# Requesting the depthwise stage's first loads inside the linear stage, and normalising the linear stage's first image inside the modulation stage

**Profiler page.** The page is one execution under the profiler, slowest core; times in us unless marked ns, Lnnn a source line. Parts: engine busy times, 40 slices in busy tenths (PEclk is TensorE's granted clock), DMA queues, the critical chain, the costliest instruction groups (busy, mean ns, idle before and its releaser), DMA issues. The chain is left out here.

```text
span 5373.1 us, 93043 instructions
## 1 busy us (share of the span) xinstructions
PE 3023.5 (56%) x39604; PEld 2643.3 (49%) x39604; DVE 3301.6 (61%) x4084; ACT 1723.2 (32%) x3209; POOL 2852.9 (53%) x2614
## 2 busy tenths in 40 slices
PE   2873235669644466569644466579744563554333
PEld 2872135559533355469533365469633453543222
DVE  4357843575678755675688666666779655454333
ACT  1223424721333235522234246422333242240000
POOL 1000000365566655665565666665666766777776
PEclk9965655569767666759666676769666755665555
DMA  6541174568633575658523566659433657554333
GB/s 165 121 83 23 29 137 129 151 141 190 137 92 106 123 195 165 177 131 194 135 80 108 148 169 183 163 138 208 126 98 97 164 165 179 174 164 124 103 105 93
DMA packets 776762, 727.31 MB, mean 135 GB/s; under 512 B 575244, under 2 KB 677036, under 8 KB 771916
## 3 DMA queue, kind: packets, MB, share of 16 engines
q1 hardware_dynamic: 651931, 381.46, 30.9%
q0 software_dynamic: 124416, 339.90, 21.9%
HBM read 601.34 MB, written 136.73 MB: 137 GB/s over the span
## 5 line engine op out<-in xcount | busy, mean ns | idle before, releaser
L2146 POOL DMA_INDIRECT e_gb<-corner_table,e_idx x2592 | 2838.3, 1095 | 2500.8 <-DMA e_cws<-cw_all 1043.8
L2208 DVE TENSOR_TENSOR e_vw<-e_gb,e_pc 128x1024 f32<-128x1024 f32 x576 | 773.0, 1369 | 692.7 <-DMA e_gb<-corner_table,e_idx 671.8
L2174 PE MATMUL e_pv<-shifts,e_vw 128*128 128x128 f32 x2768 | 557.5, 373 | 390.8 <-DVE e_vw L2215 390.8
L2174 PEld LDWEIGHTS e_pv<-shifts,e_vw 128*128 128x128 f32 x2768 | 461.1, 195 | 424.6 <-DVE e_vw L2215 401.8
L488 PE MATMUL e_pw<-wk,e_vt 128*64 128x64 f32 (+1 forms) x2880 | 333.7, 290 | 447.2 <-DVE e_xr L2226 236.6
L488 PEld LDWEIGHTS e_pw<-wk,e_vt 128*64 128x64 f32 (+1 forms) x2880 | 287.1, 197 | 512.0 <-issue 269.8
L2184 ACT ACTIVATE e_vt<-e_pv 128x512 f32<-128x512 f32 x288 | 182.4, 633 | 791.8 <-PE e_pw L2174 783.3
L502 PE MATMUL b_p<-b_x,b_tt 100*100 100x96 f32 x4096 | 375.6, 251 | 2.0 <-ACT b_x L815 2.0
L502 PEld LDWEIGHTS b_p<-b_x,b_tt 100*100 100x100 f32 x4096 | 370.3, 169 | 2.4 <-issue 1.6
L489 PE MATMUL e_pw<-wk,e_vt 128*64 128x64 f32 (+1 forms) x2880 | 335.0, 291 | 0.0
L2215 DVE TENSOR_TENSOR e_vw<-e_vw 128x1152 f32<-128x1152 f32 x230 | 322.5, 1402 | 7.9
(11 more groups left out here) (310 smaller groups left out, 7125.6 us busy)
## 6 DMA issues: line engine op xcount, KB each, us to landing
e_gb<-corner_table,e_idx POOLq DMA_INDIRECT x2592
d_px<-x_halo SPq DMA_DIRECT2D x32, 1152.0 KB
corner_table<-f_xn SPq DMA_DIRECT2D x128, 288.0 KB
b_tt<-zl_copies SPq DMA_DIRECT2D x128, 273.0 KB
b_tt<-zl_copies SPq DMA_DIRECT2D x128, 195.0 KB
f_xall<-xpad SPq DMA_DIRECT2D x10, 2400.0 KB
x_halo<-d_xo SPq DMA_DIRECT2D x128, 144.0 KB
d_wd<-wd_rows SPq DMA_DIRECT2D x8, 1890.0 KB
```

The source lines that it names most:

```text
L2146: nc.gpsimd.indirect_dma_start(self.gb[k][:, 4 * q:4 * q + 4, :].rearrange("p a c -> p (a c)"), None, T.table[m], off)\
L2174: last = nc.tensor.matmul(dst, vw[:, a, 2 * q:2 * q + nq, :].rearrange("p k c -> p (k c)"), T.ident[:, :], start=(a == 0), stop=(a == n - ...
L2208: v.tensor_tensor(dst, self.gb[k][:, 4 * k0:4 * k1, :].rearrange("p (k a) c -> p k a c", a=4), bc(w, [128, k1 - k0, 4, C], 3), ALU.mult).t ...
```

**Starting point.**

- time, median of 3: 5363.71 us (5361.05 to 5369.22)
- the profiled execution's own time: 5375.03 us
- its span: 5373.1 us
- DVE busy: 3301.6 us (61%)
- PE busy: 3023.5 us (56%)
- POOL busy: 2852.9 us (53%)
- ACT busy: 1723.2 us (32%)
- DMA traffic: 727.31 MB, mean 135 GB/s
- granted TensorE clock, mean share of full speed: 0.675

**Computes.**

```python
x = x + L0(gn(x))   # focal modulation: three depthwise convolutions, gates, modulator, LayerNorm, projection
x = x + L1(gn(x))   # LayerNorm, fp8-quantised linear to a|b, relu(a) * b, fp8-quantised linear back
x = x + L2(gn(x))   # 7x7 depthwise circular convolutions and sigmoid gates, an 8-step scan in log space, projection
x = x + L3(gn(x))   # 3x3 deformable convolution: offsets, bilinear corner gathers, projection

# L1, row by row:
h = (x2 - mu) * rsqrt(var + eps) * ln_w + ln_b
ab = _fp8_linear(h, w1)
a, b = split(ab, 2, axis=-1)
out = _fp8_linear(relu(a) * b, w2)      # _fp8_linear quantises each row by its own maximum
```

**Modification.** Three loads move ahead, and one image's preparation.

- D's patches of its first image (`d_px`) and the load of its second image (`d_xs`) are requested from L's last step but one. The patches wait for L's last quantisation, and the image for the stores of L's images 0 to 2. In the last group's second part both stay where they were.
- L's first image is loaded in C one step sooner. Its group norm, LayerNorm statistics, LayerNorm and scaling (`normalise`, `square_h`, `std_h`, `rstd_h`, `layer_norm`, `h_scaled`) run within the last steps of C. Only `h_quantised` stays in L. These local functions become methods, with the same bodies.
- The SBUF tiles of L are laid out in another order with gaps, so that what is written early does not lie on what C or L still use.
- The weights in `STEPS` follow: 16 units go from L to C, so that the plan puts some tiles elsewhere.

```diff
 class StageC:
-    STEPS = [2, 8, 8, 4] + [8, 9, 12, 8] * (NI - 1) + [8, 1, 7, 6] + [6, 2, 1, 1]
+    STEPS = [2, 8, 8, 4] + [8, 9, 12, 8] * (NI - 1) + [8, 9, 7, 6] + [8, 2, 7, 1]
...
+        if k == 3:
+            self.after.load(sp, G, 0)
         if k == 4:
-            self.after.load(sp, G, 0)
             self.after.load(sp, G, 1)
... (ScalarE)
+        if k == NI and p == 1:
+            self.after.square_h(act, G, 0)
+        if k == NI and p == 2:
+            self.after.std_h(act, G, 0)
+        if k == NI + 1 and p == 0:
+            self.after.layer_norm(act, G, 0)
... (VectorE)
+        if k == NI and p == 1:
+            self.after.normalise(dve, link, G, 0)
+        if k == NI and p == 3:
+            self.after.rstd_h(dve, link, G, 0)
+        if k == NI + 1 and p == 2:
+            self.after.h_scaled(dve, link, G, 0)
...
 class StageL:
-    STEPS = [14, 16] + [14, 7, 10, 10, 10, 9, 8] * (NI - 1) + [14, 8, 6, 10, 10, 8, 12] + [1]
+    STEPS = [6, 8] + [14, 7, 10, 10, 10, 9, 8] * (NI - 1) + [14, 8, 6, 10, 10, 8, 12] + [1]
... (SyncE)
+        if k == len(self.STEPS) - 2:
+            sp.wait_ge(S.l_gq, 2 * NI * (G + 1))
+            self.after.patches(sp, G * NI, 0)
+            sp.wait_ge(out[0], 32 * (G + 1))
+            sp.wait_ge(out[1], 32 * G + 16)
+            self.after.load_x(sp, G * NI + 1, 1)
... (ScalarE)
         if k == 0:
             self.st.enter(act, G, 3)
             between()
-            square_h(0)
-            std_h(0)
         if k == 1:
-            layer_norm(0)
             h_out(0)
             between()
... (VectorE)
         if k == 0:
             self.st.enter(dve, G, 3)
-            normalise(0)
-        if k == 1:
-            rstd_h(0)
-            h_scaled(0)
             h_quantised(0)
...
 class StageD:
         if k == 1:
             self.st.enter(sp, P.G, P.stage)
-            load_x(1)
+            if P.first:
+                self.load_x(sp, P.base + 1, 1)
             for part in range(2):
                 dst = self.wd[:, C // 2 * part:C // 2 * (part + 1), :, :]
-                if part == 1:
-                    sp.wait_ge(S.n_out, 224 * (P.base + 1))
-                    patches(0)
+                if part == 1 and P.first:
+                    self.patches(sp, P.base, 0)
```

More of the change, by code:

```diff
@@ L1084, in __init__ @@
         S = self.S
+        self.eg = sb("eg", [128, J // 2, F])
+        self.hq = sb("hq", [128, J, 2, C], BF16)
+        self.ra = sb("ra", [128, 3, F])
+        sb("gap1", [128, 88])
+        self.s1, self.s2, self.rs, self.bs, self.sx2, self.am, self.fs, self.hm = \
+            [sb(n, [128, J]) for n in ("s1", "s2", "rs", "bs", "sx2", "am", "fs", "hm")]
+        sb("gap3", [128, 40])
+        self.g = sb("g", [128, J, F])
+        self.ht = sb("ht", [128, J, 128], BF16)
+        self.ot = sb("ot", [128, J, C])
+        self.gq = sb("gq", [128, J, F], BF16)
+        self.gt = sb("gt", [128, J, 2, 128], BF16)
+        self.so = sb("so", [128, 2, J])
+        sb("gap2", [128, 104])
         self.xn = sb("xn", [128, J, C])
         self.ex = sb("ex", [128, J, C])
[L1087 to L1097, removed]
         self.xs = sb("xs", [128, 3, J, C])
@@ L1201, in pe, with square_h, std_h, layer_norm @@
             self.st.leave(pe)
+    def square_h(self, act, G, m):
+        nc, S = self.nc, self.S
+        act.wait_ge(S.l_xn, NI * G + m + 1)
+        nc.scalar.activation(self.ex[:, :, :], self.xn[:, :, :], ACT.Square).then_inc(S.l_sqh, 1)
+    def std_h(self, act, G, m):
+        nc, S = self.nc, self.S
+        act.wait_ge(S.l_var, NI * G + m + 1)
+        nc.scalar.activation(self.rs[:, :], self.s2[:, :], ACT.Sqrt).then_inc(S.l_std, 1)
+    def layer_norm(self, act, G, m):
+        nc, S = self.nc, self.S
+        act.wait_ge(S.l_rstd, NI * G + m + 1)
+        for j in range(J):
+            last = nc.scalar.activation(self.xn[:, j, :], self.xn[:, j, :], ACT.Identity, scale=self.rs[:, j:j + 1], bias=self.bs[:, j:j + 1])
+        last.then_inc(S.l_ln, 1)
@@ new lines, in normalise @@
+    def normalise(self, dve, link, G, m):
+        nc, T, S, gn, v = self.nc, self.T, self.S, self.gn, self.nc.vector
+        xn, shape = self.xn[:, :, :], [128, J, C]
+        self.loaded(dve, G, m)
+        link(v.tensor_tensor(xn, self.xs[:, m % 3, :, :], gn.rows(T.norm1[:, m, 0, :], 128, J), ALU.mult))
+        v.tensor_tensor(xn, xn, gn.rows(T.norm1[:, m, 1, :], 128, J), ALU.add).then_inc(S.l_xn, 1)
+        dve.wait_ge(S.l_xn, NI * G + m + 1)
+        link(v.tensor_reduce(self.s1[:, :], xn, AX.X, ALU.add))
+        link(v.tensor_scalar(self.s1[:, :], self.s1[:, :], -1.0 / C, None, ALU.mult))
+        link(v.tensor_tensor(self.hm[:, :], self.s1[:, :], self.s1[:, :], ALU.mult))
+        dve.wait_ge(S.l_sqh, NI * G + m + 1)
+        link(v.tensor_reduce(self.s2[:, :], self.ex[:, :, :], AX.X, ALU.add))
+        link(v.scalar_tensor_tensor(self.s2[:, :], self.s2[:, :], 1.0 / C, self.hm[:, :], ALU.mult, ALU.subtract))
+        v.tensor_scalar(self.s2[:, :], self.s2[:, :], 0.0, 1e-5, ALU.max, ALU.add).then_inc(S.l_var, 1)
@@ new lines, in rstd_h, with h_scaled @@
+    def rstd_h(self, dve, link, G, m):
+        nc, T, S, gn, v = self.nc, self.T, self.S, self.gn, self.nc.vector
+        xn, shape = self.xn[:, :, :], [128, J, C]
+        dve.wait_ge(S.l_std, NI * G + m + 1)
+        polished(nc, link, self.rs[:, :], self.hm[:, :], self.s2[:, :])
+        v.tensor_tensor(self.bs[:, :], self.s1[:, :], self.rs[:, :], ALU.mult).then_inc(S.l_rstd, 1)
+    def h_scaled(self, dve, link, G, m):
+        nc, T, S, gn, v = self.nc, self.T, self.S, self.gn, self.nc.vector
+        xn, shape = self.xn[:, :, :], [128, J, C]
+        dve.wait_ge(S.l_ln, NI * G + m + 1)
+        link(v.tensor_tensor(xn, xn, bc(T.lnw[:, :], shape, 1), ALU.mult))
+        link(v.tensor_tensor(xn, xn, bc(T.lnb[:, :], shape, 1), ALU.add))
+        link(v.tensor_reduce(self.hm[:, :], xn, AX.X, ALU.max, apply_absolute_value=True))
+        link(v.tensor_scalar(self.hm[:, :], self.hm[:, :], 1e-12, 1.0 / FP8_MAX, ALU.max, ALU.mult))
+        link(v.reciprocal(self.s2[:, :], self.hm[:, :]))
+        link(v.tensor_tensor(xn, xn, bc(self.s2[:, :], shape, 2), ALU.mult))
@@ L1205, in act @@
         NT = J // 6 + J // 3
[L1207 to L1219, removed]
         def h_out(m):
@@ L1268, in act @@
             if ahead:
-                square_h(m + 1)
+                self.square_h(act, G, m + 1)
             g_scaled(m, 1)
@@ L1272, in act @@
             if ahead:
-                std_h(m + 1)
+                self.std_h(act, G, m + 1)
         if p == 3 and ahead:
-            layer_norm(m + 1)
+            self.layer_norm(act, G, m + 1)
         if p == 4:
@@ L1305, in quantise @@
             last.then_inc(done, 1) if done is not None else link(last)
[L1307 to L1332, removed]
         def h_quantised(m):
@@ L1387, in dve @@
         if p == 2 and ahead:
-            normalise(m + 1)
+            self.normalise(dve, link, G, m + 1)
         if p == 3:
@@ L1391, in dve @@
             if ahead:
-                rstd_h(m + 1)
+                self.rstd_h(dve, link, G, m + 1)
         if p == 4:
@@ L1397, in dve @@
             if ahead:
-                h_scaled(m + 1)
+                self.h_scaled(dve, link, G, m + 1)
         if p == 6:
@@ L1439, in __init__, with load_x, patches @@
         self.psn = pb[4][:, 6 * C:8 * C]
+    def load_x(self, sp, i, m):
+        xs, d, sem = self.xs[m % 2], self.T.x2[i], self.x_in[m % 2]
+        row = list(xs.ap[0])[0]
+        for h, w0, n, x in ((0, 3, NR + 3, 0), (0, 0, 3, W - 3), (1, 0, NR + 3, NR - 3), (1, NR + 3, 3, 0)):
+            dst = apv(xs, h * row + w0 * C, [[2 * row, H], [1, n * C]])
+            sp.dma_start(dst, apv(d, x * C, [[W * C, H], [1, n * C]])).then_inc(sem, 16)
+    def patches(self, sp, i, m):
+        S = self.S
+        sp.wait_ge(S.n_out, 224 * (i + 1))
+        d = self.T.xh[i % NI]
+        step = YD * BC_ * C
+        px = self.px[:, m % 2, :, :, :]
+        for r, (p0, dp, n) in enumerate(self.SLICES):
+            src = apv(d, r * BC_ * C, [[step, n], [1, NPAT * C]])
+            sp.dma_start(apv(px, p0 * list(px.ap[0])[0], [[dp * list(px.ap[0])[0], n], [1, NPAT * C]]), src).then_inc(self.p_in[m % 2], 16)
     def sp(self, sp, P, k):
@@ L1446, in sp @@
             return
[L1448 to L1453, removed]
         def store(m):
@@ L1467, in store @@
                     sp.dma_start(dst, src).then_inc(S.n_out, 16)
[L1469 to L1475, removed]
         if k == 0:
-            load_x(0)
+            self.load_x(sp, P.base, 0)
         if k == 1:
             self.st.enter(sp, P.G, P.stage)
-            load_x(1)
+            if P.first:
+                self.load_x(sp, P.base + 1, 1)
             for part in range(2):
                 dst = self.wd[:, C // 2 * part:C // 2 * (part + 1), :, :]
-                if part == 1:
-                    sp.wait_ge(S.n_out, 224 * (P.base + 1))
-                    patches(0)
```

(9 more changed lines are left out.)

**After the run.** Change in run time: -0.98%.

The changed kernel takes 5312.20 us (median of 4, 5310.97 to 5317.83). The kernel before, measured beside it, takes 5364.94 us. The ratio is 0.9902, 95% interval 0.9889 to 0.9915: 52.7 us faster, between 46 and 60 us by the interval. The forecast was 5322 us (5290 to 5350) with 0.88 for faster.

The account below looks back on a forecast made before the run. Each group's handovers were taken to set the time, shortenings passing through wholly in the first group, partly in others. 8 + 11 + 27 = 46 us, less about 4, gave 42 us: 5322 us, range 5290 to 5350.

Parts of the forecast that it names:

- VectorE is nearly full between modulation and linear, so 2 us a group: Modulation to linear: moved work mostly displaces other DVE work, ACT's LayerNorm is still waited for; about 2 us a group, 8 in all.
- Early requests let the second image's sums begin 9 us sooner: Linear to depthwise, first group: DVE waits 10.47 us for the second image; early requests start its sums about 9 us sooner.
- The convolutions begin 15 to 20 us sooner: Linear to depthwise, first group: PE's convolutions wait for patches landing at 744.78; early requests start them 15 to 20 us sooner.
- The next convolution hangs on the second image's halo store and reload: Depthwise entry: the next convolution needs that image's halo store and reload, so the gain is nearer the smaller figure, 11 us.
- So the stage gains an estimated 11 us in the first group and 9 in each of the others: Linear to depthwise: 11 us in the first group, 9 us for each of three groups as some gather waits stay.
- Less about 4 us for gathers delayed at the end of the linear stage: End of the linear stage: delayed gathers take about 4 us off the 46 us sum, leaving 42.
- The way to the slower side: Patches collide with gathers, shifted tiles block DVE at later handovers: 20 us three times against 40, about 5385; slower 0.04.

**Why the prediction was right, and which step was wrong.**

The change brought 52.7 us (5364.94 to 5312.20 us), 42 were forecast. Its larger part, by the profiles, is that two of the loads with which the depthwise stage opened now run at the end of the linear stage, where the DMA engines had a share of 0.25: the patches and the second image, 3600 of the 7380 KB requested there up to the weights. With these early loads alone the kernel was 33 us faster (ratio 0.9928, interval 0.9906 to 0.9950). The other part is the first image's preparation in the modulation stage: alone it was 29 us (ratio 0.9945, interval 0.9928 to 0.9962). The two intervals overlap, so which is larger is settled only by the handovers of the profiles, 35.4 us against 22.5. The ratios multiply to 0.987; the whole gave 0.990, which the intervals just allow.

The early loads work through SyncE. The second image's halo store must be requested and must land before that image's patches can be requested, and that request came 7.7, 16.3, 13.6 and 12.3 us sooner in groups 1 to 4. In the first group SyncE got to the store sooner. In the others it was held by the store's 14 requests for 15.6, 15.5 and 11.0 us instead of 36.3, 36.2 and 30.2. With the patches alone early these were 13.2, 12.5 and 11.0 us, with the second image alone early 34.2, 34.3 and 30.6: taking the patches off the stage's entry is what freed it. The handover got 8.0, 13.4, 8.8 and 5.3 us shorter, in the last two groups less than the request came sooner, since VectorE's order counts as well: with the patches alone early the last group's request came 10.8 us sooner, but the second image's sums began 11.2 us later, and the handover was 6.8 us longer.

- **VectorE is nearly full between modulation and linear, so 2 us a group.** The mis-sized term: forecast 8 us, measured 22.5 in the two profiles and 29 in the run with that part alone. For the first group the reading was good: 3.3 us, of which 1.5 are the wait for the LayerNorm, cut from 6.14 to 4.64 us. But the figure was read in the one group without gather tiles and carried to the other three. There the handover got 4.5, 3.7 and 11.0 us shorter, and in the last group VectorE's idle time fell from 22.1 to 9.3 us. The preparation, spread over the last steps of the modulation stage, leaves places where a tile's work can stand in a wait: in the last group the LayerNorm's wait fell from 6.1 to 1.1 us, with a tile on VectorE right before its end, and the wait for the relu behind the linear stage's first product from 8.0 to 1.5 us, with a tile's products gone from between TensorE's transposes and that product. The forecast did not name this second wait.
- **Where the tiles stand.** The weights that place them, changed alone, moved nothing that can be told (ratio 0.9991, interval 0.9979 to 1.0003). With the preparation moved and the old weights kept, the kernel was as fast as with the new ones (5339.64 and 5337.85 us), with 4 to 5.5 us less in two groups and 6.5 more in the last.
- **Early requests let the second image's sums begin 9 us sooner.** Wrong in every group: counted from the linear stage's last quantised rows they began 3.5, 3.6, 7.7 and 7.4 us later. The depthwise stage is entered when the linear stage's last store has landed, and that store stood behind the early loads: in the first group 13.7 us to land instead of 4.1. With the patches alone early it took 10.3 us, with the second image alone 4.1, so the patches make most of the delay.
- **The convolutions begin 15 to 20 us sooner.** In the first group they began 9.6 us sooner, 7.6 of them in this handover. The patches were there, but the weights, requested on entry, were now the last to come (11.00 us of TensorE's wait). In groups 2 to 4 the first convolution came 4.3 us sooner, no sooner, and 1.3 us later.
- **The next convolution hangs on the second image's halo store and reload.** Right as the path: the gain follows that chain, wholly in the first two groups and in part in the others. But the forecast had the store come sooner because the sums did; it was the requests that no longer held SyncE.
- **So the stage gains an estimated 11 us in the first group and 9 in each of the others.** The size was good: 8.0, then 13.4, 8.8 and 5.3 us, each known to some 5 us only. As both steps to it failed, that is in part luck. A further 9.1 us went in the rest of the depthwise stage, which the forecast did not have. The patches alone gave 19 us in all, the second image alone 18, both 33: within the noise the two add up.
- **Less about 4 us for gathers delayed at the end of the linear stage.** Seen in the last group: a wait of 6.7 us for a gather came into the linear stage's last steps, whose end took 60.5 us instead of 55.9 from the last image's quantised rows, and more stood right behind; in the other groups the end took no longer. The way to the slower side, a collision of some 20 us in three groups, did not come about: in the last group the waits for gathers grew by 11.5 us ahead of the second image's sums and fell by 20.6 us behind them, since the same bytes left the entry of the depthwise stage.

The Trainium skill says under "DMA: Bandwidth & Descriptors", "Queues, rings and completion order", that on each DMA engine the descriptors of one issuing engine are consumed in ring order. The trace agrees as far as it can show it: the small store requested behind 3600 KB landed after 13.7 us instead of 4.1. The same page holds, under "Issuing engines are not separate DMA queues", that the time to initiate a DMA on the sequencer is "usually small relative to the DMA itself". It was not here: in the second group before, SyncE stood 36.27 us in the 14 requests of the halo store, of the 40.18 us from the first of them to the request for the patches, which waits for the store to land.

Open: single profiles of handovers that no edit touched (L to D with the kernel before, with the weights alone and with the first image's preparation alone) differ by up to 7 us in sum and 5 in one group, so the split between patches and image within one group is not settled. Why the halo store's requests take so long beside the patches and weights is not shown either, only that they do. A kernel that puts the last store ahead of the early loads was not tried.

**What to carry to other kernels.**

Look for the stretch where the DMA share is low right before one where it is full, and move requests there; then look at what waits for a small store or load behind them. The stage handover here paid 14 instead of 4 us for its last store, and whatever was still requested on entry went out that much later: with only the patches moved, VectorE waited 16.5 instead of 10.5 us for the image. Read a handover in every group and not only in the simplest one: the moved preparation was worth 3 us without interleaved tiles and 11 with them. Look at how long the issuing engine is held in its requests, and not only at when the data lands.

**What the hardware showed that was not expected.**

- Requests held the issuing engine long while much was under way: three requests of weights made of 168-byte rows took SyncE 23.65 us before and 24.29 us with the second image early, and the 14 of the halo store took it 36.27 us in the second group before, against 15.58 us after (10.97 us in the last group after, 30.22 before).
- A store of 576 KB took 4.1 us to land with little else under way (DMA share 0.25), 10.3 us behind 2880 KB of loads and 13.7 us behind 3600 KB.
